# A linear attention whose keys are copied by ScalarE, and a norm joined with its projection

### What is the reference?

```python
x = x + _L0_attn_ref(_layernorm(x), ...)                 # linear attention, below: the change acts here
x = x + _L0_xattn_ref(_layernorm(x), ctx, ctx, mask, ...) # 512 keys of the context: here too
...
x = x + _L2_xattn_ref(_layernorm(x), ctx, ...)            # 512 keys of the context: here too
...
x = x + _L3_attn_ref(_layernorm(x), ...)                  # 256 keys of x: here too
x = x + _L3_xattn_ref(_layernorm(x), ctx, ctx, mask, ...) # 256 keys of the context: here too
...
def _L0_attn_ref(x, w_qkv, w_out, b_out):                 # HEADS = 16, DIM_HEAD = 64
    q, k, v = jnp.split(x @ w_qkv, 3, axis=-1)
    q, k, v = (to_heads(q), to_heads(k), to_heads(v))
    q = jax.nn.softmax(q * SCALE, axis=-1)
    k = jax.nn.softmax(k, axis=-2)
    context = jnp.einsum('bhnd,bhne->bhde', q, k)
    out = jnp.einsum('bhde,bhnd->bhne', context, v)
    return out.transpose(0, 2, 1, 3).reshape(B, N, inner) @ w_out + b_out
def _L0_xattn_ref(pre_query, pre_key, pre_value, mask, Wq, bq, ...):   # the others differ in mask and bias
    q, k, v = (pre_query @ Wq.T + bq, pre_key @ Wk.T + bk, pre_value @ Wv.T + bv)   # 16 heads of 8
    ...
```

### What does the change do?

In the linear attention the copies of the turned keys (`k_kept`) go from VectorE to ScalarE; the first two turnings are followed by one key projection and then by the other two turnings; the first query projection and its maximum stand ahead of the last two key projections. The stacks of keys are set to one in the opening block, and a row of zeros is loaded into them by DMA; GpSimd's multiplication of the whole stacks with a column of `consts` is gone. In the narrow attentions the fetch, the norm and the projection become one block: the norm's helpers are cut into steps for one tile (class `Norm`, same operations), and each engine's list interleaves them with the units of the projection. Units of the context's keys do not wait for rescaled tiles. `keep_clock` keeps its 24 matmuls. The other users of the norm keep their order.

```diff
@@ -345,26 +370,32 @@
             sp.dma_start(first.masks, c.io["masks"]).then_inc(g["loaded"].sem, 16)
             sp.dma_start(first.kmask, c.io["kmask"]).then_inc(g["loaded"].sem, 16)
 
+            sp.wait_ge(g["made"].sem, g["made"].at(4))
+            for i in range(2):
+                for e in range(2):
+                    sp.dma_start(c.k_stack[i][64 * e + ROW_MASK:64 * e + ROW_MASK + 1, :, :], c.io["zeros"].bitcast(BF16).rearrange("p (a n) -> p a n", a=PAIRS))\
+                      .then_inc(g["loaded"].sem, 16)
+
...
@@ -372,11 +403,12 @@
                 pool.memset(c.v_pad[i][:, :, :, :], 0.0).then_inc(g["cleared"].sem, 1)
             for i in range(2):
                 pool.memset(c.q_stack[i][:, :, :], 1.0).then_inc(g["made"].sem, 1)
+                pool.memset(c.k_stack[i][:, :, :], 1.0).then_inc(g["made"].sem, 1)
             pool.wait_ge(g["cleared"].sem, g["cleared"].at(2))
             for i in range(2):
                 pool.memset(c.v_pad[i][:, :, :, DH:DH + 1], 1.0).then_inc(g["made"].sem, 1)
-    norm_advance(c)
-    g.advance(x_in0=16, x_in1=16, x_in2=16, x_in3=16, consts_in=16, mean_made=1, cleared=2, made=4)
+    norm.advance()
...
@@ -384,17 +416,11 @@
 
 
     g, first = c.sig, FirstLoads(c)
-    for i in range(2):
-        pool.memset(c.k_stack[i][:, :, :], 1.0).then_inc(g["made"].sem, 1)
-    pool.wait_ge(g["loaded"].sem, g["loaded"].at(32))
+    pool.wait_ge(g["loaded"].sem, g["loaded"].at(96))
 
     pool.tensor_scalar(c.mask_b[:, :], first.masks, -1.0, -NEG, ALU.add, ALU.mult).then_inc(g["made"].sem, 1)
 
     pool.tensor_scalar(c.kmask_b[:, :], first.kmask, 0.0, NEG, ALU.is_equal, ALU.mult).then_inc(g["made"].sem, 1)
-    pool.wait_ge(g["made"].sem, g["made"].at(4))
-    for i in range(2):
-        pool.tensor_scalar(c.k_stack[i][:, :, :], c.k_stack[i][:, :, :], c.consts[:, 0:1], None,
-                           ALU.mult).then_inc(g["made"].sem, 1)
 
 
...
+                def turn(u):
+                    t, q4 = u // 2, u % 2
+                    if u == 0:
+                        pe.wait_ge(g["k_exp"].sem, g["k_exp"].at(s * 4))
+                    if u < 2:
+                        if not (first and par == 1):
+                            pe.wait_ge(g["context_kept"].sem, g["context_kept"].at((s - 2) * 2 + u + 1))
+                    else:
+                        pe.wait_ge(g["k_kept"].sem, g["k_kept"].at(b * 4 + u - 1))
+                    for j in range(4):
+                        mm = pe.transpose(ps[:, 4 + u % 2, j * P:(j + 1) * P],
+                                          kexp[prv][:, 4 * q4 + j, t * P:(t + 1) * P], c.ident[:, :])
+                    mm.then_inc(g["k_turned"].sem, 1)
                 if back:
-                    for u in range(4):
-                        t, q4 = u // 2, u % 2
-                        if u == 0:
-                            pe.wait_ge(g["k_exp"].sem, g["k_exp"].at(s * 4))
-                        if u < 2:
-                            if not (first and par == 1):
-                                pe.wait_ge(g["context_kept"].sem, g["context_kept"].at((s - 2) * 2 + u + 1))
-                        else:
-                            pe.wait_ge(g["k_kept"].sem, g["k_kept"].at(b * 4 + u - 1))
-                        for j in range(4):
-                            mm = pe.transpose(ps[:, 4 + u % 2, j * P:(j + 1) * P],
-                                              kexp[prv][:, 4 * q4 + j, t * P:(t + 1) * P], c.ident[:, :])
-                        mm.then_inc(g["k_turned"].sem, 1)
+                    turn(0)
+                    turn(1)
                 if front:
                     pe.wait_ge(g["staged"].sem, g["staged"].at(s + 1))
                     k_proj(0)
+                if back:
+                    turn(2)
+                    turn(3)
+                if front:
                     k_proj(1)
                 if back:
                     pe.wait_ge(g["q_soft"].sem, g["q_soft"].at(s * 2))
@@ -508,9 +540,9 @@
                                                start=(t == 0), stop=(t == 1))
                         mm.then_inc(g["context"].sem, 1)
                 if front:
+                    q_proj(0)
                     k_proj(2)
                     k_proj(3)
-                    q_proj(0)
                 if back:
                     pe.wait_ge(g["context_kept"].sem, g["context_kept"].at(s * 2))
...
@@ -543,6 +575,15 @@
 
                         act.wait_ge(g["out_proj"].sem, g["out_proj"].at(s - 1))
                     act.activation(xst[par], c.xn[:, bass.ds(s * S, S)], ACT.Identity).then_inc(g["staged"].sem, 1)
+                if back:
+                    for u in range(4):
+                        t, q4 = u // 2, u % 2
+                        if u == 0 and not (first and par == 1):
+
+                            act.wait_ge(g["context"].sem, g["context"].at(b * 2))
+                        act.wait_ge(g["k_turned"].sem, g["k_turned"].at(b * 4 + u + 1))
+                        act.activation(ktok[:, t, q4 * NT:(q4 + 1) * NT], ps[:, 4 + u % 2, :], ACT.Identity).then_inc(g["k_kept"].sem, 1)
+                if front:
                     for u in range(4):
                         act.wait_ge(g["k_max"].sem, g["k_max"].at(s * 4 + u + 1))
                         for j in range(2):
@@ -595,13 +636,9 @@
                         dve.wait_ge(g["q_soft"].sem, g["q_soft"].at(s * 2 + t - 1))
                     dve.reciprocal(qrec[t], qsum[t]).then_inc(g["q_recip"].sem, 1)
                 if back:
-                    for u in range(4):
-                        t, q4 = u // 2, u % 2
-                        if u == 0 and not (first and par == 1):
-
-                            dve.wait_ge(g["context"].sem, g["context"].at(b * 2))
-                        dve.wait_ge(g["k_turned"].sem, g["k_turned"].at(b * 4 + u + 1))
-                        dve.tensor_copy(ktok[:, t, q4 * NT:(q4 + 1) * NT], ps[:, 4 + u % 2, :]).then_inc(g["k_kept"].sem, 1)
+                    if not (first and par == 1):
+                        dve.wait_ge(g["context_kept"].sem, g["context_kept"].at(b * 2))
+                    dve.wait_ge(g["k_exp"].sem, g["k_exp"].at(s * 4))
                     dve.reciprocal(krec, ksum[prv]).then_inc(g["k_recip"].sem, 1)
                 if front:
                     k_max(0)
@@ -617,9 +654,9 @@
                                                    krec[r, 4 * u:4 * u + 4].unsqueeze(2).to_broadcast([64, 4, 64]), ALU.mult)
                         mm.then_inc(g["context_kept"].sem, 1)
                 if front:
+                    q_max(0)
                     k_max(2)
                     k_max(3)
-                    q_max(0)
                     q_max(1)
                     q_sum(0)
                     q_sum(1)
@@ -629,7 +666,7 @@
                     dve.scalar_tensor_tensor(xb, ps[:, 7, 0:S], bo, xb, ALU.add, ALU.add).then_inc(g["residual"].sem, 1)
             dve.wait_ge(g["cleared"].sem, g["cleared"].at(1))
             steps(ENG.DVE, step)
...
+    norm = Norm(c, Carver(c, A_REST), var=(4, 4, 4, 4), spread=(2, 3, 2, 3))
+    TS = range(T // NT)
     NKU = nk // S
-    PER = 1 + NKU
-    units = []
-    for t in range(NTI):
-        units.append(("q", qpart, (0, 1, 2), t))
-        units += [("k", kpart, (0, 1, 2), NKU * t + j) for j in range(NKU)]
+    RING = (5, 6, 7, 0, 1)
+
+
+    units, used = [], []
+
+    def count(x, u):
+        used.append(("rest", len(units)))
+        units.append((x, u))
+        if x == "k":
+            used.append(("v_kept", sum(y == "k" for y, _ in units) - 1))
+    if from_ctx:
+        for x, u in (("k", 0), ("k", 1), ("q", 0), ("k", 2), ("q", 1), ("k", 3), ("q", 2), ("q", 3)):
+            count(x, u)
+        for u in range(4, 4 * NKU):
+            count("k", u)
+    else:
+        for t in TS:
+            count("q", t)
+            count("k", t)
+    first = 1 + max(units.index(x) for x in [("q", 0)] + [("k", u) for u in range(NKU)])
+    nv = sum(x == "k" for x, _ in units)
...
+            load_weights(c, sp, slot, name)
+            if from_ctx:
+                src = c.io["ctxT"].rearrange("p (b s) -> p b s", b=B)
+                for t in TS:
+                    sp.dma_start(fold(kv_src[:, 2 * t * nk:2 * (t + 1) * nk], (2, nk)), src[:, 2 * t:2 * t + 2, 0:nk])\
+                      .then_inc(g[f"ctx_in{t}"].sem, 16)
+
+            sp.wait_ge(g["parts"].sem, g["parts"].at(first))
             store_parts(c, sp, "q", nk, 0, 1, g["stored_first"].sem)
...
+            def tile(t):
+                unit("q", t)
+                if not from_ctx:
+                    unit("k", t)
+
+            for t in TS:
+                norm.mean(pe, t)
+            norm.variance(pe, 0)
+            for t in TS:
+                if from_ctx:
+                    unit("k", t)
+                if t > 1:
+                    pe.wait_ge(g["ln_scaled"].sem, g["ln_scaled"].at(t - 1))
+                norm.spread(pe, t)
+                if t < 3:
```

(175 more changed lines are left out.)

117 lines of the change are left out of this document (54 added, 63 removed).

### What does the profiler show before the change?

One profiled execution on the slowest core, in us unless ns is written; L12 is line 12 of the kernel. 1 busy time (PEld: TensorE's weight loads), 2 busy tenths in 40 slices (PEclk: granted clock), 3 DMA queues, 4 the chain that ended last, 5 costly groups with the idle time before them and its releaser, 6 DMA issues. The chain is left out here.

```text
span 1827.2 us, 30868 instructions
## 1 busy us (share of the span) xinstructions
PE 1512.1 (83%) x10823; PEld 763.1 (42%) x10823; DVE 1030.1 (56%) x1982; ACT 784.3 (43%) x1375; POOL 469.7 (26%) x654
## 2 busy tenths in 40 slices
PE   6588789999975999868985888889846888788798
PEld 4466652444442444425652452222323333433266
DVE  4367557888435222264555748998274574367334
ACT  3133242767722333402531044777424465346434
POOL 7411130000013444240034530000003454245300
PEclk8799996999987999978987899999966899899988
DMA  2000044211020000000000045221000520242000
GB/s 89 1 0 0 0 146 146 77 52 47 6 112 1 0 1 0 0 1 29 28 6 0 1 132 161 88 55 38 15 0 18 186 66 19 95 153 66 8 8 24
DMA packets 82095, 85.60 MB, mean 47 GB/s; under 512 B 7080, under 2 KB 67752, under 8 KB 81608
## 3 DMA queue, kind: packets, MB, share of 16 engines
q1 hardware_dynamic: 82000, 84.37, 14.6%
HBM read 51.24 MB, written 32.51 MB: 46 GB/s over the span
## 5 line engine op out<-in xcount | busy, mean ns | idle before, releaser
L1137 ACT ACTIVATE arena<-ps 128x1024 f32<-128x1024 f32 x256 | 261.9, 1023 | 116.1 <-PE ps L1046 115.3
L1031 PE MATMUL ps<-k_stack,q_stack 49*128 49x512 bf16 x512 | 196.6, 399 | 14.3 <-DVE small L1161 13.0
L1158 DVE CUSTOM_DVE_ANT_0 small<-ps,mask_b 128x512 bf16<-128x512 f32 x256 | 168.8, 689 | 42.7 <-PE ps L1031 41.8
L1046 PE MATMUL ps<-q_stack,k_stack 51*128 51x256 bf16 x1024 | 192.2, 275 | 0.5 <-ACT arena L1137 0.4
L1161 DVE TENSOR_REDUCE small<-ps 128x1 f32<-128x512 f32 x256 | 162.0, 685 | 21.7 <-PE ps L1031 20.5
L1347 DVE TENSOR_REDUCE small<-ps 128x6 f32<-128x768 f32 x128 | 122.6, 958 | 76.0 <-PE ps L1229 74.4
L1058 PE MATMUL ps<-arena,v_pad 128*32 128x256 f32 x2048 | 163.2, 393 | 1.1 <-ACT arena L1137 1.1
L1323 ACT ACTIVATE arena<-ps 128x384 f32<-128x384 f32 x256 | 117.9, 488 | 70.7 <-PE ps L1248 69.9
L931 POOL TENSOR_SCALAR_AFFINE_SELECT arena<-arena 128x256 f32<-128x256 f32 x256 | 101.9, 406 | 79.3 <-ACT arena L1323 78.9
L2398 DVE TENSOR_TENSOR arena<-ps,arena 128x512 f32<-128x512 f32 x64 | 44.3, 692 | 121.0 <-PE ps L2364 119.6
L2413 POOL TENSOR_TENSOR arena<-arena 128x512 f32<-128x512 f32 x64 | 80.9, 1264 | 109.4 <-DVE arena L2398 107.4
(11 more groups left out here) (344 smaller groups left out, 3132.3 us busy)
## 6 DMA issues: line engine op xcount, KB each, us to landing
q_stack<-q_scratch SPq DMA_DIRECT2D x128, 96.0 KB
k_stack<-k_scratch SPq DMA_DIRECT2D x64, 192.0 KB
k_scratch<-arena SPq DMA_DIRECT2D x8, 768.0 KB, 3.9
k_stack<-k_scratch SPq DMA_DIRECT2D x64, 96.0 KB
q_scratch<-arena SPq DMA_DIRECT2D x4, 1152.0 KB, 5.8
arena<-in_ctxT SPq DMA_DIRECT2D x8, 512.0 KB, 7.0
k_scratch<-arena SPq DMA_DIRECT2D x8, 512.0 KB, 4.7
k_scratch<-arena SPq DMA_DIRECT2D x16, 256.0 KB, 4.4
```

What stands on the lines that cost most here:

```text
L1031: pe.matmul(ps[:, t, :], c.q_stack[par][64 * e:64 * e + ROW_MAX, pr, t * P:(t + 1) * P], c.k_stack[par][64 * e:64 * e + ROW_MAX, pr, :], s ...
L1046: mm = pe.matmul(ps[:, bank, (ch % 2) * S:(ch % 2 + 1) * S], c.k_stack[prv][64 * e:64 * e + ROWS, pr, ch * P:(ch + 1) * P], c.q_stack[prv] ...
L1137: act.activation(buf.probs[i % 8], ps[:, bank:bank + 2, :].rearrange("p a n -> p (a n)"), ACT.Exp, scale=scale).then_inc(g["probs"].sem, 1)
L1158: dve.tensor_tensor_reduce(buf.junk[t], ps[:, t, :], c.mask_b[:, M_X + t * SC:M_X + (t + 1) * SC], 1.0, FLOOR, op0=ALU.add, op1=ALU.max, a ...
```

### How fast was the old version?

| what | before |
|---|---|
| median of 3 runs | 1824.13 us (1821.38 to 1824.88) |
| profiled execution: its time, its span | 1828.95 us, 1827.2 us |
| share busy: PE, DVE, ACT, POOL | 83%, 56%, 43%, 26% |
| mean granted TensorE clock | 0.903 of full |
| linear attention: its first and last TensorE and VectorE work | 19.64 us to 229.51 us |
| one of its steps: from one start of the later two key projections to the next | 112.09 to 135.10, 23.0 us |
| TensorE in a step: context; one query projection; two key projections; 16 matmuls of the folding | 3.90; 1.88; 1.89 (3.45 at the slow place); 1.95 us |
| VectorE in a step: a maximum of queries, the subtraction, the sum, the reciprocal | 1.22, 1.23, 1.21, 0.25 us |
| copy of a turned bank by VectorE (L604); a ScalarE pass over a bank of the same size (L556) | 0.64; 0.60 us |
| first narrow attention: end of the linear attention to the first work of the attention itself | 229.51 to 269.97 us |
| in it: VectorE's passes of the norm, x and rescaling; VectorE's and ScalarE's passes of the projection | 0.69; 0.75, 0.68; 0.69, 0.62 us |

### Did it help?

New time over old: 0.9629, so faster.

The kernel after takes 1757.87 us (median of 4 runs, 1752.28 to 1759.35). Beside it the kernel before took 1824.51 us (4 runs, 1821.38 to 1827.84). The ratio is 0.9629, with a 95% interval of 0.9601 to 0.9657: 63 to 73 us less. The profiled execution took 1759.35 us, its span is 1757.6 us, 69.6 us under that of before. The prediction was 1747 us, with a range of 1728 to 1768 us.

A forecast was written before the change was run, and what follows sets the result against it. Bounds: GpSimd's key-stack work at the opening, a TensorE-VectorE-GpSimd loop in the steps, VectorE and ScalarE in joined blocks. 1824 less 24, 25 and 28 is 1747 us; range 1728 to 1768, 8 times in 10.

The forecast's parts named there:

- Opening: Start of the linear attention: without GpSimd's 21.22 us multiplication of key stacks, the first context comes some 24 us earlier.
- Steps: Linear attention loop: ScalarE's copies and reordered projections cut a step from 23.0 to 19.4 us, 25 us over seven steps.
- Blocks: Four narrow attentions: joining fetch, norm and projection gives 7 us less each, 28 together.
- The term for the start: Narrow attentions: joining removes one block's start of about 2 us in each.
- the other term: Narrow attentions: norm and projection overlap, with some 21 us of work each for VectorE and ScalarE; some 20 us saved.
- The way to slower: Linear attention loop: TensorE without pauses held at the lower clock, eight steps cost 96 us more, about 1843 us; slower 0.02.

### Why was the prediction right in its sum and wrong in one of its terms?

The forecast was 77 us less (1747 us); measured were 67 us less (1757.87 us, ratio 0.9629). The main cause of the gain is the linear attention, which ends at 179.9 us where it ended at 229.5: 49.6 of the 69.6 us by which the spans differ. The prediction had 49 for it. The narrow blocks gave 13.1 us where 28 were forecast, and a gain of 10.0 us in the first attention proper, for which the prediction had no term, made up for most of that.

**Opening: right.** It said that GpSimd's 21.22 us of multiplying the key stacks held the first context, and that this would come 24 us earlier. The first scaling starts 26.5 us earlier (58.90 to 32.39 us). With the opening changed alone it started 22.9 us earlier and the linear attention ended 22.8 us earlier. Of the other 3.6 us, 3.1 come from the queries' place: with the first query projection put back behind the last keys, the first scaling started at 35.48 us.

**Steps: nearly the right total from two errors.** A step runs from one first scaling of queries by GpSimd to the next. The prediction said that TensorE, held up by VectorE's late copies of the turned keys, loses 3.3 us a step, and that a step goes from 23.0 to 19.4 us. The wait was there (2.9 us a step in the mean) and is gone. But it took one step of 23.0 us for all. Steps before took 21.0 us at full clock and up to 23.0 when the clock fell, 21.9 on average. In the step that it read, two key projections behind the wait ran at the low clock (3.45 us and not 1.89), and that is in the 3.3. The new step was put at 19.4 us by adding durations; it takes 18.7, since groups of matmuls overlap (context, queries, keys, folding and queries start 3.7, 1.7, 1.7 and 1.8 us apart, where 3.9, 1.9, 1.9 and 1.95 us were added up). So it is 3.2 us a step from the second on; seven steps together are 20.9 us shorter, and from the first scaling to the end of the linear attention 23.1 us less (170.6 to 147.5), where 25 were forecast; with the steps changed alone the linear attention ended 23.0 us earlier. That the two errors, a step too long before and too long after, nearly cancelled is luck. Of the 2.3 us that a step loses at full clock, putting the copies back on VectorE gives back 1.1, and putting the queries back 1.1. Each was put back with the other left, and the order of turnings was not tried by itself, so how the 2.3 us divide among the three is not shown. The rest of the 3.2 is the clock: in three of the seven steps before it fell for a part right behind the wait for the copies (2.6 to 2.8 us). In the steps after it was low only at the start of the first (0.86 in the mean).

**Blocks: the step that failed.** Each of the four narrow attentions now has one block for fetch, norm and projection. The prediction took VectorE's and ScalarE's 21 us of work as what a joined block has to do, added 2 us for a start that goes, and so expected 7 us less for each, 28 in all. The blocks gave 4.8, 2.7, -1.3 and 6.9 us, 13.1 in all, and 16.3 when they were joined without the other changes. The term for the start was right in kind and near in size: from the end of the sublayer before to the first norm matmul it was 2.98, 3.18, 1.05 and 3.91 us, as TensorE waited for the block that issues the loads, and it is 0.32 us now. That is 9.8 of the 13.1 us, where 8 were forecast. What failed is the other term, the overlap of norm and projection: some 20 us were forecast for it, and 3.3 came (6.5 with the blocks joined alone). TensorE was left out: between the first norm matmul and the end of the first block's projections it was busy already before the change, as the window says (columns as the busy time of PE, PEld, DVE, ACT, POOL, then clock, DMA share and GB/s).

```profile
232.50:264.30 31.80, 30.75 (x160) 21.38 (x161) 18.14 (x30) 18.05 (x33) 10.87 (x10) 0.92 0.41 144
```

After the change the same work fills its time too.

```profile
180.20:210.10 29.90, 28.58 (x160) 20.56 (x162) 18.50 (x31) 18.14 (x33) 11.43 (x10) 1.00 0.58 188
```

Interleaved, it stays about 29 us. The window is 1.9 us shorter, and TensorE's busy time in it 2.2 us, as the clock was 1.00 and not 0.92. So what joining saved in this block is the pause at its start and some time at the low clock. With each values projection done twice, which gives TensorE alone 21.6 us more, the blocks took 17.3 us more while VectorE and ScalarE had the same work: TensorE bounds them. In the third block TensorE ran at the low clock for longer than before (0.86 against 0.91 in the mean), and the gain of 0.8 us that it has without the other changes turned into a loss of 1.3. That loss is of the clock and not of the order: with the copies back on VectorE, and with the queries back, the same block took 28.0 us at 0.93 and 0.92, 0.7 us less than before the change.

**Not in the sum: the clock elsewhere, and luck.** The attention proper behind the first of these blocks, whose code is unchanged, took 10.0 us less. Its start before, then its start after:

```profile
270.50:306.60 36.10, 35.24 (x106) 7.41 (x107) 25.73 (x79) 4.65 (x7) 1.67 (x6) 0.57 0.44 143
```

```profile
216.00:242.40 26.40, 24.16 (x108) 6.80 (x108) 24.98 (x80) 4.69 (x7) 1.71 (x6) 1.00 0.59 195
```

About the same number of matmuls (106 and 108) keep TensorE busy for 35.24 us where the clock is at 1.2 GHz for most of the stretch, and for 24.16 us at 2.4 GHz. The kernel after and six variants, each with some part of the change, all ran this stretch at the full clock. So no part can be named as its cause; whether each execution of the kernel before has it is open too, as only one was traced. The output projection of the last narrow attention lost 4.3 us in the same way (22.2 to 26.5 us, clock 1.00 to 0.78). It lost about that also with the opening alone and with the steps alone, and not with the blocks alone; with the copies back on VectorE it took 22.8 us at 0.97, and with the queries back 23.0 us at 0.96. Together these stages gave more than they took. Without the 10.0 us of the attention the spans would differ by some 60 us (69.6 less 10.0), by my estimate, so that the time came within 11 us of the forecast is luck in good part.

```profile
1711.20:1733.40 22.20, 16.63 (x128) 6.59 (x128) 7.57 (x10) 6.31 (x9) 5.00 (x4) 1.00 0.00 1
```

```profile
1637.30:1663.80 26.50, 21.92 (x128) 7.79 (x128) 7.66 (x10) 6.31 (x9) 5.02 (x4) 0.78 0.00 1
```

The way to slower that the prediction named, TensorE held at the lower clock in the loop, did not come: from the second step on the clock is 1.00 after; it had been lower in some of the steps before, which had the longer waits.

### What carries over to other kernels?

Before joining blocks to overlap them, add up the busy time of every engine in the stretch, TensorE too: where one is busy for 30.75 of 31.8 us, interleaving can win little more than the gaps between the blocks. Take a loop's step from all its passes and look at the granted clock beside each, and for a new step count from start to start, not durations. Look at what an idle-looking engine does ahead of its first work on the path: preparation for later stages had held the whole kernel for 23 us.

### What did the runs show of the hardware?

- GpSimd needed 10.61 us to multiply 128x4096 bf16 in place with a column of the constants, 2.6 ns for each element of a partition, but 3.92 us for a pass with two constants over 128x4480 uint8, 0.88 ns each. The Trainium skill, "GPSIMD Engine Reference", section "4.1 Engine selection", puts one-input work on GpSimd roughly at line rate and two-input work at about twice VectorE's time. The second roughly agrees: a subtraction of 128x512 takes 1.16 us there, VectorE's passes of that size 0.69, so 1.7 times. The multiplication was much slower than the first would have it: VectorE's passes here take 1.2 ns for each element of a partition (1.22 us over 128x1024).
- An 8x2048 int32 comparison took GpSimd 7.09 us, more than the 3.92 us over all 128 partitions of the mask: having only 8 partitions did not make it short (3.5 ns for each element of a partition, though it is another operation on another type).
- The granted clock shifts between executions of one kernel. One kernel gave 1760.36 us at 0.925 and 1777.00 to 1778.95 us at 0.913 to 0.914; the kernel before gave 1819.22 us at 0.907 and 1842.68 at 0.890. The Trainium skill, "TensorE: Matmul & The Clock Gate", "Part 1: The HAM clock gate", says that the monitor of activity runs freely, so that one kernel shows other counts of slow matmuls from run to run. These times are in line with it, though no run here shows the cause of their spread. A stage's own time in the trace, with its clock beside it, told the parts of this change apart better than whole times with intervals of 5 us and more on either side.
